# A new order of an eight-core transformer block, with other warm-up products and another opening

### Which function is being tuned?

```python
# block 0
q, k, v = per-head x @ wq, ctx @ wk, ctx @ wv
scores = where(mask == 0, -1e20, q k^T) / sqrt(256)
x = layernorm(softmax(scores) v @ w_out + b_out + x, g1, beta1)
x = layernorm(relu(x @ w_ff1 + b_ff1) @ w_ff2 + b_ff2 + x, g2, beta2)
# block 1
h = layernorm(x);  x = x + mha(h, h, h, tgt_mask)
h = layernorm(x);  x = x + mha(h, ctx, ctx)
h = layernorm(x);  x = x + relu(h @ ff_w1 + ff_b1) @ ff_w2 + ff_b2
```

### Which lines change?

The costs of the steps and the rules of `order_ops()` are replaced (among other things a delay where VectorE and GpSimd work at once, and what each transfer adds until it lands), and with them the table of ranks, so nearly all engines get a new order; a transfer of the model still queues on one wire in the order of issue. Warm-up products are counted from each idle stretch of TensorE and go to whichever bank is free at its start, ahead of the wait for the bank of the step. In the opening the mask is the second load of the sync queue (it was the third of ScalarE's), its row for the first lane goes out ahead of the other raw keys, the head product is spread before the row of zeros is made, and the second lane's raw keys are cleared on GpSimd instead of VectorE. The small steps "ng" (negated maxima, in two parts) and the addition of the layernorm's epsilon are written as reductions.

```diff
-WARM_US, WARM_SHARE, WARM_MOST, WARM_FIRST, WARM_NEXT = 0.22, 0.6, 40, 7, 3
...
+WARM_US, WARM_SHARE, WARM_MARGIN, WARM_FIRST, WARM_NEXT = 0.22, 0.8, 0.1, 7, 3
...
+OCCUPIES = {
+    "tensor": {"qp": (0.86, 0.16), "mx": (0.24, 0.26), "ex": (0.24, 0.26), "mx1": (0.68, 0.16), "ex1": (0.68, 0.16),
...
+    "vector": {"mx": (1.13, 0.09), "qp": (0.6, 0.09), "ka": (0.6, 0.09), "ct": (0.6, 0.09), "q": (0.78, 0.09),
...
-COST = {
-    ("vector", "mx"): 1.15, ("vector", "ng"): 0.43, ("vector", "pt"): 0.66, ("vector", "nz"): 1.15, ("vector", "y"): 0.65,
-FREE_AT = {"tensor": 5.4, "vector": 7.0, "scalar": 4.6, "gpsimd": 4.8, "sync": 4.6}
+FREE_AT = {"tensor": 5.3, "vector": 5.6, "scalar": 5.2, "gpsimd": 5.2, "sync": 6.0}
...
-BONUS = {('window', 'tensor'): 0.1, ('window', 'vector'): 0, ...
+BONUS = {'window': {'tensor': 0.0559323, 'vector': 0.11336, ...
@@ -389,21 +341,32 @@
             if mode is not None and mode != now:
                 us = us + 0.1
             mode = now
+            if at > free[e] + 0.05:
+                us = us + 0.1
+        if e == "vector":
+            if kind in SHARED:
+                begins = at + SHARED[kind]
+                if pool_end > begins:
+                    us = us + (pool_end - begins)
+                shared = (begins, at + us)
+            else:
+                shared = (shared[0], -1.0)
+        if e == "gpsimd" and kind != "load":
+            if shared[0] - 0.1 <= at < shared[1] - 0.02:
+                free["vector"] = max(free["vector"], at + us)
+            pool_end = at + us
         end = at + us
         free[e] = end
-        done[x] = end + TAIL_US[e]
+        done[x] = end + lag
         if kb:
             wire = max(wire, end) + kb / KB_PER_US
-            done[x] = wire + LATENCY_US
+            done[x] = wire + lands
         for give in gives:
-            units[give[0]][unit_of[give]] = done[x] + HOP
-        order[e].append((at, end, x[1]))
-        pool[e].discard(x)
-        left -= 1
-        for y, early in after.get(x, ()):
+            units[give[0]][unit_of[give]] = done[x] + GIVEN[e]
+        order[e].append((at, end, x[1], clear, spot))
+        for y, w in after[x]:
             waiting[y] -= 1
-            begin = LANDS.get(y, 0.0) if y[1][0] != "load" else bonus.get(("at", y[1][1]), 0.0)
-            ready[y] = max(ready.get(y, begin), done[x] + HOP - early)
+            ready[y] = max(ready[y], (end if y[0] == e and e not in ("vector", "sync") and not kb else done[x]) + w)
             if not waiting[y]:
                 pool[y[0]].add(y)
     return order, unit_of, max(done.values())
...
@@ -454,17 +417,17 @@
 
 
 
-    count, lack, now = {}, 0.0, taken[0][0]
-    for start, end, x in taken:
-        lack = max(0.0, lack + WARM_SHARE * (start - now))
-        fits = not (x[0] == "pv" and x[3] % 2 or x[0] in ("o", "ff2") and x[3])
-        count[x] = min(WARM_MOST, int(lack / WARM_US)) if fits else 0
-        lack = max(0.0, lack - count[x] * WARM_US + (WARM_SHARE - 1.0) * (end - start))
-        now = end
-    return count
-
-
-WARMERS = warmers(ORDER["tensor"])
+    count, spots, last = {}, {}, {}
+    for start, end, x, clear, spot in taken:
+        count[x] = int(WARM_SHARE * max(0.0, start - clear - WARM_MARGIN) / WARM_US) if clear < start else 0
+        spots[x] = (*spot, last.get(spot))
+        for name, key in OPS["tensor", x][2]:
+            if name in ("one", "pair"):
+                last[name, UNIT[name, key]] = key
+    return count, spots
+WARMERS, WARM_SPOTS = warmers(ORDER["tensor"])
 
 
 class Signal:
...
@@ -711,11 +675,20 @@
             @blk.sync
             def _(sp):
 
+                def mask_row(s):
+                    masks = R_ROWS + PARTS * R_MASK
+                    sp.dma_start(k_raw[masks::HROWS, s], rows[0:HALVES, s:s + 1].bitcast(F32).to_broadcast([HALVES, SLOTS, S])
+                                 ).then_inc(k_rows_set[s], 16)
                 sp.dma_start(consts[:], dram["consts"]).then_inc(landed["consts"], 16)
+                sp.dma_start(mask0_raw, dram["mask0"].partition_broadcast(MAX_ROWS)).then_inc(landed["mask0"], 16)
                 sp.wait_ge(raw_cleared, 1)
                 for r in (0, 1):
                     sp.dma_start(*raw_pairs(r, 0, 1)).then_inc(landed["kraw0_first"], 16)
                 sp.wait_ge(raw_cleared, 2)
+                sp.wait_ge(rows_ready, 1)
+                mask_row(0)
                 for r in (0, 1):
                     sp.dma_start(*raw_pairs(r, 1, PAIRS)).then_inc(landed["kraw0"], 16)
 
@@ -731,21 +704,18 @@
                     elif kind == "rows":
 
                         if l == 0:
-                            if not past("sp", rows_ready, 1):
-                                sp.wait_ge(rows_ready, 1)
-                            if not past("sp", raw_cleared, 2 + s):
-                                sp.wait_ge(raw_cleared, 2 + s)
+                            sp.wait_ge(raw1_cleared, 1)
+                            mask_row(s)
+                            continue
                         if not past("sp", exp_full.sem, scores_left(l, s)):
                             sp.wait_ge(exp_full.sem, scores_left(l, s))
                         zeros, masks = R_ROWS + PARTS * R_MAX, R_ROWS + PARTS * R_MASK
-                        if l:
-                            sp.dma_start(q_stack[zeros::PARTS * LOW_ROW, s].bitcast(F32),
-                                         rows[:, ZEROS:ZEROS + 1].bitcast(F32).to_broadcast([MAX_ROWS, SLOTS, S])
-                                         ).then_inc(q_rows_set[s], 16)
+                        sp.dma_start(q_stack[zeros::PARTS * LOW_ROW, s].bitcast(F32),
+                                     rows[:, ZEROS:ZEROS + 1].bitcast(F32).to_broadcast([MAX_ROWS, SLOTS, S])
+                                     ).then_inc(q_rows_set[s], 16)
                         if l < 2:
-                            n = ZEROS if l else s
-                            sp.dma_start((k_stack[masks::HROWS, s].bitcast(F32) if l else k_raw[masks::HROWS, s]),
-                                         rows[0:HALVES, n:n + 1].bitcast(F32).to_broadcast([HALVES, SLOTS, S])
+                            sp.dma_start(k_stack[masks::HROWS, s].bitcast(F32),
+                                         rows[0:HALVES, ZEROS:ZEROS + 1].bitcast(F32).to_broadcast([HALVES, SLOTS, S])
                                          ).then_inc(k_rows_set[s], 16)
                     elif kind in ("stq", "stk"):
...
@@ -760,6 +730,7 @@
 
                 nc.gpsimd.memset(v_ones[:], 1.0)
                 nc.gpsimd.memset(minus_half[:], -0.5).then_inc(ones_set, 1)
+                nc.gpsimd.memset(k_raw[:, 1], 0.0).then_inc(raw1_cleared, 1)
                 pool.wait_ge(ones_set, 1)
                 row_at = {k: slice(RI[ROWS[k][0]], RI[ROWS[k][-1]] + 1) for k in TOKEN_ROWS}
...
@@ -877,7 +848,6 @@
             def _(act):
                 act.dma_start(col[:], dram["cols"]).then_inc(landed["cols"], 16)
                 act.dma_start(xT(0), dram["xT"][0].rearrange("p f t -> p (f t)")).then_inc(landed["xT0"], 16)
-                act.dma_start(mask0_raw, dram["mask0"].partition_broadcast(MAX_ROWS)).then_inc(landed["mask0"], 16)
 
                 act.wait_ge(raw_cleared, 1)
                 act.dma_start(*raw_pairs(2, 0, 1)).then_inc(landed["kraw0_first"], 16)
@@ -991,13 +961,13 @@
                 dve.wait_ge(landed["mask0"], 16)
                 nc.vector.tensor_scalar(rows[:, 0:LANES].rearrange("p s k -> p (s k)"), mask0_raw, 0.0, L0_MASKED,
                                         ALU.is_equal, ALU.mult).then_inc(rows_ready, 1)
-                nc.vector.tensor_scalar(rows[:, ZEROS], mask0_raw[:, 0:S], 0.0, None, ALU.mult).then_inc(rows_ready, 1)
                 dve.wait_ge(heads_product, 1)
                 q0_from = one_ps[:, 1, 0, 0:P].rearrange("p (x c) -> p c x", c=PAIRS).unsqueeze(3)
                 nc.vector.tensor_scalar(q0_w.rearrange("p c (x r) -> p c x r", r=PARTS)[:, :, :, 0:R_ROWS],
                                         q0_from.to_broadcast([P, PAIRS, P // PARTS, R_ROWS]),
                                         E ** -0.5 / HD ** -0.5, None, ALU.mult).then_inc(q0_ready, 1)
-                nc.vector.memset(k_raw[:, 1], 0.0).then_inc(raw_cleared, 1)
+                nc.vector.tensor_scalar(rows[:, ZEROS], mask0_raw[:, 0:S], 0.0, None, ALU.mult).then_inc(rows_ready, 1)
+                nc.vector.memset(mv[:, :, :, 2:3], EPS).then_inc(eps_set, 1)
 
                 for step in BY["vector"]:
                     kind, l, s = step[:3]
...
@@ -1090,18 +1060,18 @@
                         if l:
                             if not past("dve", dense_full.sem, dense_full.after(("nm", l - 1, s, hs))):
                                 dve.wait_ge(dense_full.sem, dense_full.after(("nm", l - 1, s, hs)))
-                        parts = nm_tok[:, s, hs].rearrange("p t (h c k) -> p t c h k", h=HALVES, c=2)
-                        high, low = parts[:, :, 0], parts[:, :, 1]
```

(98 more changed lines are left out.)

105 lines of the change are left out of this document (40 added, 65 removed), and 17 rows, old and new, of tables (COST, LOAD_KB, OCCUPIES).

### Where does the old version spend its time?

The page is one execution under the profiler, slowest core; times in us unless marked ns, Lnnn a source line. Parts: engine busy times, 40 slices in busy tenths (PEclk is TensorE's granted clock), DMA queues, the critical chain, the costliest instruction groups (busy, mean ns, idle before and its releaser), DMA issues.

```text
span 218.0 us, 3915 instructions; the slowest of 8 cores (213.4 to 218.0 us)
## 1 busy us (share of the span) xinstructions
PE 192.9 (88%) x1564; PEld 133.7 (61%) x1564; DVE 152.2 (70%) x291; ACT 101.1 (46%) x162; POOL 68.8 (32%) x91
## 2 busy tenths in 40 slices
PE   7664589889979999979999999998878999999994
PEld 3232234455469999947756667577434555889982
DVE  4769889976885156589979676779999868650101
ACT  2494237499954437211362635813117778151210
POOL 6399437107867485932000003003000004030000
PEclk9999599999999999999999999999999999999999
DMA  6783027032725423272630000324410000000011
GB/s 136 175 292 120 14 51 229 23 119 72 232 96 141 174 60 135 72 289 75 268 147 3 9 4 6 145 65 177 152 51 3 6 5 3 2 0 3 0 48 48
DMA packets 7538, 19.87 MB, mean 91 GB/s; under 512 B 1188, under 2 KB 1580, under 8 KB 7168
## 3 DMA queue, kind: packets, MB, share of 16 engines
q0 software_dynamic: 2592, 11.08, 15.9%
q1 hardware_dynamic: 4536, 8.00, 10.5%
q10 hardware_dynamic: 392, 0.55, 1.2%
HBM read 12.41 MB, written 0.52 MB: 59 GB/s over the span
## 4 chain that ended last, share of the span: by engine, by line
PE 56%; DVE 30%; ACT 5%; issue 3%; POOL 3%; DMA 2%; ACTq 0%; DVEq 0%; POOLq 0%
DVE m_tok L1082 13%; PE one_ps L1193 13%; PE one_ps L1347 12%; PE one_ps L1405 7%; PE pair_ps L1387 7%; PE one_ps L1329 5%; PE pair_ps L1382 5%; ACT probs L977 3%; DVE nm_tok L1104 2%; DMA hid<-in_mask 2%; PE one_ps L1284 2%; PE one_ps L1316 1%; DVE q_stack L1016 1%; DVE hT L1064 1%; PE pair_ps L1199 1%
## 5 line engine op out<-in xcount | busy, mean ns | idle before, releaser
L1082 DVE TENSOR_REDUCE m_tok<-pair_ps 128x4 f32<-128x1024 f32 x48 | 56.6, 1216 | 7.2 <-PE pair_ps L1387 7.1
L977 ACT ACTIVATE probs<-pair_ps 128x1024 f32<-128x1024 f32 x48 | 47.1, 1021 | 26.8 <-PE pair_ps L1387 26.4
L873 POOL TENSOR_TENSOR res<-y,row 128x256 f32<-128x256 f32 x12 | 8.5, 731 | 85.3 <-DVE y L1140 81.9
L1140 DVE TENSOR_TENSOR y<-one_ps,res 128x512 f32<-128x512 f32 x10 | 6.9, 692 | 33.3 <-issue 13.8
L1347 PE MATMUL one_ps<-ff_w,hid 128*128 128x256 f32 x128 | 29.3, 379 | 0.0
L1193 PE MATMUL one_ps<-hT,ff_w 128*128 128x256 f32 x192 | 26.5, 291 | 1.8 <-DVE pv_t L1114 1.2
L1193 PEld LDWEIGHTS one_ps<-hT,ff_w 128*128 128x128 f32 x192 | 24.2, 188 | 3.4 <-DVE hT L1064 1.6
L1387 PE MATMUL pair_ps<-k_stack,q_stack 64*128 64x256 f32 x192 | 23.4, 335 | 3.0 <-POOL k_stack L788 1.8
L1405 PE MATMUL one_ps<-probs,v_ones 128*32 128x256 f32 x384 | 25.3, 384 | 0.7 <-ACT probs L977 0.7
L961 ACT ACTIVATE hid<-one_ps,col 128x256 f32<-128x256 f32 x32 | 13.4, 471 | 26.9 <-PE one_ps L1193 25.4
L1347 PEld LDWEIGHTS one_ps<-ff_w,hid 128*128 128x128 f32 x128 | 23.7, 190 | 2.9
(11 more groups left out here) (115 smaller groups left out, 283.0 us busy)
## 6 DMA issues: line engine op xcount, KB each, us to landing
q_stack<-qT SPq DMA_DIRECT2D x12, 256.0 KB, 2.5
ff_w<-in_ff POOLq DMA_DIRECT2D x4, 512.0 KB, 5.5
ff_w<-in_ff POOLq DMA_DIRECT2D x2, 1024.0 KB, 5.1
ff_w<-in_qkv POOLq DMA_DIRECT2D x2, 768.0 KB, 5.5
k_stack<-kT SPq DMA_DIRECT2D x6, 256.0 KB, 2.6
k_stack<-ctxT SPq DMA_DIRECT2D x6, 256.0 KB, 2.7
row<-in_rows POOLq DMA_DIRECT2D x2, 512.0 KB, 5.9
probs<-in_ctxT POOLq DMA_DIRECT2D x3, 256.0 KB, 3.6
```

Of the source, the lines that this page charges most:

```text
L977: nc.scalar.activation(probs[:, UNIT["probs", key], kt].rearrange("p n s -> p (n s)"), pair_ps[:, UNIT["pair", step]].rearrange("p h k s - ...
L1082: nc.vector.tensor_reduce(found, pair_ps[:, UNIT["pair", step]], AX.X, ALU.max).then_inc(taken(step).sem, 1)
```

### How long did it take before?

| | us |
|---|---|
| device time, median of 3 runs | 221.45 (220.9 to 223.47) |
| span of the profiled execution, slowest core | 218.0 (cores: 213.4 to 218.0) |
| TensorE (PE) busy | 192.9 (88%) |
| VectorE (DVE) busy | 152.2 (70%) |
| ScalarE (ACT) busy | 101.1 (46%) |
| GpSimd (POOL) busy | 68.8 (32%) |

### What was expected?

It took TensorE's waits and warm-up products to bound the stretches changed, with VectorE on the path in the opening. Gains of 5.5 us in the first 30 us, 2.5 and 2.5 later gave 221.45 - 10.5 = 211 us, range 204 to 218.5.

### What happened to the run time?

The edit saved 3.1% of the run time.

Five runs of the kernel after took 214.55 us in the median (213.31 to 216.08), beside 221.45 us (219.47 to 223.47) for five of the kernel before: a ratio of 0.969, 95% interval 0.962 to 0.976. Throughout, ratios leave out runs in which one die ran longer at a lower clock or the whole run was over 1.5% above the fastest, while medians are of all runs.

A forecast was written before the change was run, and what follows sets the result against it.

The forecast's parts named there:

- the sum: Whole kernel: 5.5 us from the first 30 us, 2.5 and 2.5 us later; 221.45 - 10.5 = 211 us.
- The opening and the held-up instruction: First 30 us: earlier query product, clearing moved to GpSimd, low part as reduction; about 7 us, 5.5 counted.
- The held instruction: Low part of the negated maxima, first 30 us: from 4.24 us to about 0.3 as a reduction, up to 4 us gained.
- The step that failed: After the first 30 us: 2.5 us in the second score stretch and 2.5 us in the three stretches between.
- the second score stretch: 150 to 180 us: about a quarter of 10.1 us without useful products comes back, 2.5 us.
- the middle: The three stretches between the first 30 us and the second score stretch: 2.5 us gained.
- The warm-up term: Second score stretch: warm-up products on any free bank, with the finer-cost order, give back 2.5 of 10.1 us.
- The rival: Whole kernel: in-order queues stall, or the clock falls to 1.2 GHz for some 15 us more; about 226 us; slower 0.08.

### Why the time fell within the range, and which step of the sum failed

**The cause of the gain.** The kernel went from 221.45 to 214.55 us (0.969). Most of it came in the head, the stretch up to the first of the ten residual sums (the additions that close a stage of a lane): on the mean core the last sum comes 6.1 us sooner, and 4.9 of them are there at the first. The main cause that the runs show is that VectorE's two small instructions for the negated maxima no longer stand still beside GpSimd's additions. Written as reductions in the kernel before, with its order, opening and warm-up products kept, they took 2.0% off it (interval 0.8 to 3.2). Before, the second of them, a two-input instruction on 128x16 elements, spanned 4.24 us on four of the eight cores and 0.18 us on the others, and the first was held on all eight, once for about 0.5 us and once for about 1.1; as reductions neither took over 0.2 us on any core. The 4.24 us row is not the whole of it: the four cores without it also reach the last sum 4.8 us sooner with the reductions, and only a part of that was traced to single rows.

How the 3.1% splits is rough. With the new order, loads and warm-ups alone the ratio was 0.988 (0.976 to 1.000); with the new opening or the reductions besides, 0.979 each; with both, 0.969. These are about 1% each, but the intervals overlap, and that the order alone brings anything is not shown.

**The opening and the held-up instruction, priced at 5.5 us: right in size, in part by luck.** The first residual sum starts at 45.4 us in the mean of the cores, 50.3 before: 4.9 us sooner, and 6.1 us on the two profiled cores (53.1 and 47.0). The held instruction became a reduction of 0.19 us, where 0.3 was the estimate. Three things in it were off. The first query product was to start 1.4 us sooner and started 0.74 us sooner. The holds of the first small instruction, on every core, were not counted as a gain. And the hold-up was taken for a property of one instruction; it can strike whatever VectorE instruction of an exposed kind meets GpSimd's run of additions. In the new order that is the preparation of the causal mask: held for 4.11 us on core 0, 4.95 us on core 1 and, in two rows, 0.92 and 3.03 us on core 7, and on core 0 the score products then wait 4.06 us for the maxima. Holding GpSimd's additions back until the mask column is done took after from 0.969 to 0.951, intervals apart. So the saving was given back in part on the same two engines, a few microseconds earlier.

**The step that failed: 5.0 us behind the head.** 2.5 us were to come in the second score stretch, from warm-up products that no longer stand between a freed bank and its product, and 2.5 us in the middle from the order. From the first residual sum to the last, the mean core took 162.2 us before and 161.0 after: 1.2 us. From the first sum to the sixth, the middle, it took 93.4 us in both; from the sixth to the eighth, which takes in the second score stretch, 43.4 and 42.9: 0.5 us of the 2.5.

- The warm-up term was read from time without useful products, which did fall by 10.12 - 6.86 = 3.3 us in the stretch from 150 to 180 us, and over the whole span from 46.4 to 35.7 us. But the useful products' own busy time rose from 171.6 to 177.1 us, half of that gain, at a granted clock of 0.960 in place of 0.984 (the two profiled cores). An idle slot filled is not a microsecond saved when the products in it run longer.
- In the second score stretch the warm-up products did give time, and the lower clock took most of it back. From the sixth sum to the eighth every core of before took 43.4 us at a granted clock of 1.00. With the old warm-up products put into the new order, five cores took 43.0 us at 1.00 and three 44.0 to 44.1 us at 0.96. After took 42.3 to 42.5 us on six cores at 0.96, about 1.6 us less at the same clock, but 44.4 and 44.8 us on the two cores at 0.88 and 0.89. In three variants of after that keep its order and warm-up products (GpSimd's additions held back, two mask instructions put off, the old opening), four cores ran the stretch at 1.00 and took 41.6 to 42.0 us. So at full clock some 1.4 to 1.8 of the 2.5 us come, and at the clock that was granted 0.5 did. The stretch on core 3 of before, then on cores 0 and 4 of after (the granted clock is the third number from the end):

```profile
146.02:189.42 43.40, 39.22 (x363) 24.52 (x364) 37.30 (x71) 20.90 (x30) 4.43 (x6) 1.00 0.15 57
```

```profile
143.04:185.31 42.27, 38.22 (x350) 24.07 (x351) 36.96 (x71) 22.45 (x32) 8.18 (x10) 0.96 0.25 89
```

```profile
135.22:180.06 44.84, 40.28 (x350) 26.17 (x351) 37.45 (x70) 22.16 (x32) 8.17 (x10) 0.89 0.23 84
```

- Over the whole kernel the old warm-up products in the new order raised the clock from about 0.96 to 0.98 and left the time at 214.29 us, beside 214.55. How the two effects weigh outside the second score stretch stays open.
- The new order also brought a wait that the old one had not. The chain of waits that ended last, in after, on core 0, has two long pieces of transfers (start, duration, what):

```profile
50.21 6.00 DMA hid<-in_ctxT
...
98.52 6.34 DMA ff_w<-in_qkv
```

The first is the encoder context's load, issued by GpSimd at 50.21 us. The timeline of the same core shows what it does:

```profile
56.23 0.63 ACT L871 ACTIVATE ctxT<-hid 128x512 fp32r<-128x512 f32 x1 [3.39 <-DMA hid<-in_ctxT]
...
58.74 1.13 PE L1305 MATMUL one_ps<-o_w,attn 128*128 128x256 f32 x4 [2.38 <-DVE attn L1102]
```

ScalarE waits 3.39 us for the load, VectorE's attention columns queue behind it in order, and TensorE stands still for 2.38 us. ScalarE waits there on all eight cores (0.93 to 3.39 us), and TensorE on seven (0.50 to 2.38 us). On the profiled core of before that load is not waited for, and the shares of the chain by engine show it: transfers hold 2% of the span before and 10% after.

```profile
PE 52%; DVE 26%; DMA 10%; issue 4%; POOL 3%; ACT 2%; SPq 1%; DVEq 0%; ACTq 0%; POOLq 0%
```

The two cores with the longest waits of TensorE (2.38 and 2.18 us) take 96.1 and 95.3 us from the first sum to the sixth, the other six 92.1 to 93.1. No run took this wait away, so its price is read from the trace alone; the second piece, a load of weights, was not followed.

**The rival, that the new order stalls or the clock falls: 226 us, didn't come.** Both mechanisms appear, the stall above and the lower clock, but neither outweighs the head.

The sum took 10.5 us off the kernel, and by the medians 6.9 came, 3.6 fewer. On the mean core 4.9 of the 5.5 us ahead of the first residual sum came, and 1.2 of the 5.0 us behind it.

### What carries over to other kernels?

When a tiny VectorE instruction spans microseconds, look for what GpSimd does beside it, and expect the hold-up to move to the next instruction of the kind if only that one is rewritten; keeping the two engines apart with one semaphore brought another 1.9%, where putting off two of the held instructions brought nothing clear of noise. Read such a row on every core, since the slowest core may have it and its neighbour not. Don't price idle time on TensorE as time that can be won until you know what the products that fill it cost, and when warm-up products are dropped read the stretch and its granted clock together, core by core. Don't carry a saving from one order to another: the same opening cost 1% in the old order and gained about 1%, at best estimate, in the new.

### What did the runs show of the hardware that was not expected?

VectorE can be held for a whole run of GpSimd instructions. 4.24 us on the 128x16 instruction of before cover three additions of about 1.27 us (two of keys, one of weights) and end with the last of them: it started at 19.79 us and ended at 24.03, the additions ended at 23.99. The timeline of GpSimd on that core, before:

```profile
19.67 0.60 POOL L829 DMA_DIRECT2D y<-in_x  x1
20.29 1.27 POOL L788 TENSOR_TENSOR k_stack<-k_stack,probs 128x512 fp32r<-128x512 f32 x1
21.51 1.27 POOL L795 TENSOR_TENSOR ff_w<-ff_w 128x512 fp32r<-128x512 f32 x1
22.73 1.26 POOL L788 TENSOR_TENSOR k_stack<-k_stack,probs 128x512 fp32r<-128x512 f32 x1
```

On core 0 of the same execution the same instruction started likewise 0.12 us after a transfer issue of GpSimd and 0.50 us before its next addition, and took 0.18 us:

```profile
18.75 0.60 POOL L829 DMA_DIRECT2D y<-in_x  x1
18.87 0.18 DVE L1104 SCALAR_TENSOR_TENSOR nm_tok<-m_tok,nm_tok 128x16 f32<-128x16 f32 x1
...
19.37 1.28 POOL L788 TENSOR_TENSOR k_stack<-k_stack,probs 128x512 fp32r<-128x512 f32 x1
```

So what decides whether it is held can't be read from these starts, and stays open. Which kinds are held is plainer: a cast (4.95 and 5.51 us), one-input arithmetic with a scalar (4.11 and 5.10 us) and the two-input instruction (4.24 us) were; the reductions in their place, and the 48 score maxima, were not (the longest of the maxima on after's profiled core took 1.225 us):

```profile
L1052 DVE TENSOR_REDUCE m_tok<-pair_ps x48: 1185/1214/1225, 16.3 to 169.6; 128x4 f32<-128x1024 f32 x48
```

The Trainium skill, page "SBUF — State Buffer", section "Who interferes with whom", says that copy, cast and tensor_scalar, and instructions with two SBUF inputs, can contend with GpSimd for shared ports while tensor_reduce does not on trn2, and the kinds in these rows agree. It also says that whichever of the two issues first gets the shared ports for the whole instruction and the other blocks; here the hold lasted over several additions, so on its length the measurement decides. Who came first these rows don't settle: in the kernel with the two mask instructions put off the cast that was held started 0.36 us before the addition beside it, but 0.28 us after a transfer issue of GpSimd that ran on beside it.
